# Context transposes and expert products placed later in TensorE's order

## The chip, the cores and the metric

One core of a Trainium2 chip (trn2) runs the whole kernel in one launch. The metric is device time in microseconds (us) from one execution; the number given for a kernel is the median of several.

## What is computed

The input is 32 samples of 114 tokens with 256 features each: 77 text tokens, one class token and 36 image patches. Two residual layers follow the embedding; both have 16 heads of width 16.

```python
h = concat([image_tokens(x), text_tokens(x_txt)], axis=1)      # 32 x 114 x 256
h = h + linear_attention(layernorm(h))                          # layer 1
h = h + mixture_attention(layernorm(h))                         # layer 2

def linear_attention(x):            # feature map elu + 1, causal, then @ wo
    ...
def _svd_moe(x, Wm, U, S, V, b, idx, gates):   # layer 2: q, k, v and the output
    main = einsum('bsd,od->bso', x, Wm)
    xvs = einsum('bsd,bkrd->bksr', x, V[idx]) * S[idx]
    expert = einsum('bkso,bk->bso', einsum('bksr,bkor->bkso', xvs, U[idx]), gates)
    return main + expert + b
def mixture_attention(x):           # top 2 of 8 experts for each sample, gates by softmax
    q, k, v = (_svd_moe(x, ...) for each)
    ctx = softmax(q @ k.T) @ v      # per head
    return _svd_moe(ctx, ...)       # output projection
```

All of it is in float32. So that a product runs at the faster of TensorE's float formats, most operands are kept as a high part and a low part of type fp32r, and one product is made as three (high by low, low by high, high by high). Here they are called split products. Others take plain fp32 operands: the expert products of q, k and v, the products with a head's probabilities, and every transpose.

## The kernel before

The samples are worked on in batches of four. Batches 0 to 7 are the samples in the linear layer, batches 8 to 15 the same samples in the mixture layer. The program is a software pipeline over 16 turns, one per batch g, and a turn has four blocks, one per sample s. In a turn the engines work at once on the attention of batch g, on the projections of batch g+1, on gates and transposed input of batch g+2 and on the output of batch g-1.

What each engine does, and in which order, is written out by hand in tables (`LINEAR_ORDER`, `MIXTURE_ORDER`, `BEFORE_LAST_ORDER`, `LAST_ORDER`), one list per engine. An entry is a step, a shift of the batch, and a sample or part. `MIXTURE_ORDER` serves turns 6 to 13, `BEFORE_LAST_ORDER` turn 14, `LAST_ORDER` turn 15. Steps of the other layer are skipped, so turns 6 and 7 run `MIXTURE_ORDER` with linear attention. Each engine runs its own list strictly in order, and the engines meet at semaphores only.

The steps that the change and the prediction speak of, in the order of one block on TensorE:

- `AV` (line 675): probabilities by values, 32 small products into bank psO. ScalarE's `AV` (line 854) then copies to `avT`.
- `S` (lines 614 and 596): the scores of the next sample. In the mixture layer it opens with a product (line 614) that puts minus the row maximum into psS; this one reads `mwide` and waits for it.
- `TN` (line 686): transposes of `avT` into psN. VectorE's `TN` divides by the sum and writes `ctxt` (line 1032).
- `OUT` (line 722, recorded at 540): output product of the linear layer, fp32. `OM` (recorded at 540): output product of the mixture layer, nine split products into psO. VectorE adds either to `hid` (line 1065).
- `M` (line 596, with k_half): scores turned about, whose maxima VectorE takes (`mtop`, line 973, then `mrow`, lines 977 and 979).
- `TC` (line 696): two fp32 transposes of `ctxt` into psN. In the mixture layer ScalarE's `TC` (line 864) makes `ctx_high` of it in two instructions, and VectorE's `TC` (line 1040) then `ctx_low` in two, waiting for both of ScalarE's. In the linear layer ScalarE's `TC` (line 860) makes `ctxT` and VectorE has nothing.
- The projections: `QK` (q in blocks 0, k in blocks 1, two parts each), `V` (block 2) and, for batch g+2, `XV` (block 3: three products with the experts' V). A mixture `QK` part is six split products and one expert product of 456 columns; a mixture `V` part is, for each of two samples, six split products and one expert product, 256 columns wide. ScalarE copies them to `q_full` and `k_full` (line 820) and `v_ext` (line 831), and VectorE scales the results of `XV` to `xvs` (line 1016). The second part (QK 1 or 3, V 1, XV 1 and 2) stands late in its block and is the one that the change deals with.
- `MT` (line 630): one transpose of `mrow`, from which VectorE's `MX` makes `mwide` (line 984). The sample's `S` comes right after the next `AV`.
- `XT` (line 550): in block 0, eight transposes of the normed input in two halves.

All of the projections, `MT` and `XT` share two PSUM banks called psA in turn (`ring_turns`): a step waits until the step that had its bank before has been read out. In a mixture turn `XT`'s first half comes into the bank of the second `QK` part, and its second half into the bank of `MT`, which is free once `mwide` is written. psN belongs to `TN` and `TC` in turn, psO to `AV`, `OUT` and `OM`.

In the four lists before the change `TC` stands between the output product and the second part of the projection on TensorE. ScalarE takes `TC` before it copies that part. VectorE takes `TC` behind the addition to `hid` and before `MX`.

Of the kernel before, what the change touches and what calls it, by code (L numbers as in the profile page):

```python
# [14 lines left out]
D = 256  # L15
# [10 lines left out]
T = TXT + IMG  # L26
G = 4
# [51 lines left out]
def is_mixture(g):  # L79
    return g >= NG  # L80
# [10 lines left out]
def blocks_of(g):  # L91
# [71 lines left out]
MIXTURE_ORDER = dict(  # L163
    pe=(
# [8 lines left out]
    ),  # L173
    act=(
# [4 lines left out]
    ),  # L179
    dve=(  # L180
# [8 lines left out]
    ),  # L189
    pool=(  # L190
        ("QM", 1, 0), ("QM", 1, 1), ("KM", 1, 0), ("KM", 1, 1), ("G", 2, 1), ("LN", 3), ("HB", 1),
# [3 lines left out]

BEFORE_LAST_ORDER = dict(
    pe=(
        ("AV", 0, 0), ("S", 0, 1), ("OV", -1), ("QK", 1, 0), ("TN", 0, 0), ("M", 0, 2), ("OM", -1, 0), ("TC", 0, 0),
        ("QK", 1, 1), ("MT", 0, 2),
        ("AV", 0, 1), ("S", 0, 2), ("QK", 1, 2), ("TN", 0, 1), ("M", 0, 3), ("OM", -1, 1), ("TC", 0, 1), ("QK", 1, 3),  # L200
        ("MT", 0, 3),
        ("AV", 0, 2), ("S", 0, 3), ("TN", 0, 2), ("V", 1, 0), ("M", 1, 0), ("OM", -1, 2), ("TC", 0, 2), ("MT", 1, 0),
        ("M", 1, 1), ("V", 1, 1),
# [1 line left out]
        ("M", 1, 3),  # L205
    ),
    act=(
# [4 lines left out]
    ),  # L212
# [77 lines left out]
def network(nc, A, k, out):  # L290

    with ExitStack() as c:
        def sb(name, shape, dt=F32):
            return c.enter_context(nc.sbuf_tensor(name, shape, dt))
# [13 lines left out]
        hid, ident, upper, lower, plain, u_w = (k[n] for n in ("hid", "ident", "upper", "lower", "plain", "uT"))  # L308
# [11 lines left out]
        cols = sb("cols", [128, NCOLS])  # L320
# [58 lines left out]
        xvs = [sb(f"xvs{n}", [128, GT]) for n in range(3)]  # L379
# [132 lines left out]
        with nc.Block() as block:  # L512

            @block.tensor
            def _(pe):
# [10 lines left out]
                def next_a(use, event_, g, n):  # L526
                    fill(("A", turns[use]), event_, g, n)
                    return ring(*use)

                def split_products(w, w_at, x, x_at, weights_stay):  # L530

                    wh, wl = upper[w][w_at], lower[w][w_at]
                    xh, xl = xnT[x][x_at], xnT_low[x][x_at]
                    pairs = ((wh, xl), (wl, xh), (wh, xh))
                    return list(pairs) if weights_stay else [(b, a) for a, b in pairs]

                def accumulate(ps, *products, first=True, last=True):

                    for n, (lhsT, rhs) in enumerate(products):
                        mm = nc.tensor.matmul(ps, lhsT, rhs, start=first and n == 0,  # L540
                                              stop=last and n == len(products) - 1)
                    return mm

                def XT(g):
# [9 lines left out]
                def QK(g, n):  # L554
                    mix = is_mixture(g)
                    ps = next_a(("QK", g, n, 0), full_ready if mix else qk_relu, g, n)
                    tensor, cc = divmod(n, KC)
                    name = "qk"[tensor]
                    if n == 0:
                        low_ready.wait(pe, g, KC - 1)  # L560
                        if g == 0:
                            pe.wait_ge(lin_lower, 3)
                    cols = slice(cc * 128, (cc + 1) * 128)
                    w = ("mT_" if mix else "lw_") + name
                    products = []
                    for kc in range(KC):
                        products += split_products(w, (slice(None), kc, cols), g % 2, (slice(None), kc), True)
                    if mix:
                        if cc == 0:
                            xvs_ready.wait(pe, g, tensor)  # L570
                        products.append((u_w[name][:, cols], xvs[tensor][:]))
                    accumulate(ps[:, 0:GT], *products).then_inc(qk_filled.sem, 1)

                def V(g, n):
                    mix = is_mixture(g)
                    ps = next_a(("V", g, n, 0), v_ready, g, n)
                    w = "mT_v" if mix else "lw_v"
                    if mix:
                        xvs_ready.wait(pe, g, 2)
                    for i in range(2):  # L580
                        cols = slice((2 * n + i) * T, (2 * n + i + 1) * T)
                        products = []
                        for kc in range(KC):
                            products += split_products(w, (slice(None), kc), g % 2, (slice(None), kc, cols), False)
                        if mix:
                            products.append((xvs[2][:, cols], u_w["v"][:]))
                        mm = accumulate(ps[0:T, i * D:(i + 1) * D], *products)
                    mm.then_inc(v_filled.sem, 1)

                def heads(g, s, stays, moves, filled, first):  # L590
# [42 lines left out]
                def G_(g, n):  # L633
                    if n == 0:
                        ps = next_a(("G", g, n, 0), h1_ready, g, 0)
                        pool_ready.wait(pe, g, KC - 1)
                        accumulate(ps[0:GH, 0:G], *((gw1T[:, kc], pooled[:, kc]) for kc in range(KC))
                                   ).then_inc(h1_filled.sem, 1)
                    elif n == 1:
                        ps = next_a(("G", g, n, 0), top_ready, g, 1)  # L640
                        h1_ready.wait(pe, g, 0)
                        nc.tensor.matmul(ps[0:G, 0:E], h1[:], gw2T[:], start=True, stop=True
                                         ).then_inc(lg_filled.sem, 1)
                    else:
                        ps = next_a(("G", g, n, 0), cT_ready, g, 3)
                        gate.wait(pe, g, 8)
                        nc.tensor.transpose(ps[:, 0:G], gwide[:].rearrange("p e r -> p (e r)"), ident[0:G, 0:G]
                                            ).then_inc(gt_filled.sem, 1)
# [138 lines left out]
                def EX(g, n):  # L787
# [4 lines left out]
                    for i in range(2):  # L792
# [7 lines left out]
                pe.wait_ge(two_ready, 2)  # L800
                accumulate(psO[0:2, 0:D], *((two[:, kc], wraw[:, kc]) for kc in range(PCH))).then_inc(wsum_filled, 1)
                run("pe", dict(EP=EP, ET=ET, EX=EX, XT=XT, QK=QK, V=V, S=S, M=M, MT=MT, G=G_, XV=XV, AV=AV, TN=TN,
                               TC=TC, OV=OV, OS=OS, OUT=OUT, OM=OM, PICK=PICK, WARM=WARM))

# [727 lines left out]
```

## Time and profile before

| what | before |
|---|---|
| median of 3 runs (lowest, highest) | 600.74 us (599.97, 600.87) |
| the profiled execution: its own time | 600.27 us |
| its span in the profile | 598.0 us |
| mean granted TensorE clock | 0.989 of full |
| busy: TensorE, its weight loads | 562.7 us (94%), 441.5 us (74%) |
| busy: VectorE, ScalarE, GpSimd | 419.5 us (70%), 259.9 us (43%), 241.7 us (40%) |

Times of instructions are counted from the span's start. A matmul is recorded longer than it holds the array, since one starts while the one before still drains: the distance between two starts is what it costs in a stream. Plain fp32 products are recorded as two matmuls. The views show both float formats as f32. Turn 6 lies at 205 to 246 us, turn 7 to 282 us, turn 8 to 323 us, turns 9 to 13 are 41 to 42 us each, turn 14 begins at about 529 us.

### The profile page before, as it was taken

What the parts mean: (1) busy time and instruction counts of PE and PEld (TensorE: products, weight loads), DVE (VectorE), ACT (ScalarE), POOL (GpSimd) and SP (SyncE); (2) the same over time, 40 slices, a digit from 0 to 9 for tenths busy, and PEclk for the clock granted to TensorE, in tenths of its full rate; (3) what the DMA queues carried; (4) which work ended last, traced back from release to release, by engine and by line L of the source; (5) the groups of instructions that cost most, each with busy time, mean ns of one, the idle gap of its engine ahead of it and who ended that gap; (6) DMA issues with size and microseconds to landing.
All of it is one profiled execution on the core that took longest, in us unless ns stands there. A gap on an engine that the chain in (4) does not pass through costs nothing.

```text
span 598.0 us, 14579 instructions
## 1 busy us (share of the span) xinstructions
PE 562.7 (94%) x6022; PEld 441.5 (74%) x6022; DVE 419.5 (70%) x1045; ACT 259.9 (43%) x511; POOL 241.7 (40%) x278
## 2 busy tenths in 40 slices
PE   6789989999999999999999999999999999999797
PEld 3577777877887877677677787787787877887576
DVE  7778898898797787558466667576475666574664
ACT  2354436355553553332644444535436335424342
POOL 5375437234170533255352552533334425516000
PEclk9889999999999999999999999999999999999999
DMA  8340622000000000000000001001010010010012
GB/s 306 108 152 2 185 104 73 1 12 10 1 11 2 1 2 1 2 1 1 3 2 1 2 2 32 2 2 32 2 33 1 1 34 1 1 32 2 2 33 63
DMA packets 10605, 18.81 MB, mean 31 GB/s; under 512 B 1902, under 2 KB 7966, under 8 KB 10541
## 3 DMA queue, kind: packets, MB, share of 16 engines
q1 hardware_dynamic: 9819, 17.80, 8.8%
q8 instruction: 48, 0.79, 0.5%
q0 software_dynamic: 672, 0.05, 0.2%
q14 instruction: 16, 0.13, 0.1%
q10 hardware_dynamic: 50, 0.04, 0.0%
HBM read 12.94 MB, written 3.74 MB: 28 GB/s over the span
## 4 chain that ended last, share of the span: by engine, by line
PE 82%; DVE 12%; ACT 3%; DMA 1%; issue 1%; SPq 0%; POOL 0%; DVEq 0%
PE psA L540 38%; PE psS L596 14%; PE psO L675 9%; PE psO L540 8%; PE psN L686 4%; DVE mtop L973 3%; PE psN L696 2%; PE psS L614 2%; DVE probs L965 2%; PE psA L550 2%; PE psA L630 1%; ACT q_full L820 1%; DMA hid<-z 1%; DVE ctxt L1032 1%; DMA wraw<-in_w_proj 1%
## 5 line engine op out<-in xcount | busy, mean ns | idle before, releaser
L1252 POOL TENSOR_SCALAR q_half<-q_full,parity 128x456 f32<-128x456 f32 x62 | 88.9, 1444 | 102.5 <-ACT q_full L820 90.2
L973 DVE TENSOR_REDUCE mtop<-psS 114x8 f32<-114x912 f32 x64 | 67.9, 1102 | 10.9 <-PE psS L596 10.7
L965 DVE TENSOR_TENSOR probs<-psS,mask 114x912 f32<-114x912 f32 x64 | 67.7, 1099 | 8.3 <-PE psS L596 8.2
L854 ACT ACTIVATE avT<-psO 128x456 f32<-128x456 f32 x64 | 35.2, 551 | 70.7 <-PE psO L675 70.7
L840 ACT ACTIVATE probs<-psS 114x912 f32<-114x912 f32 x64 | 56.1, 929 | 21.1 <-PE psS L596 21.1
L596 PE MATMUL psS<-q_half,k_full 32*114 32x228 f32 x1024 | 64.2, 361 | 0.3 <-DVE k_full L958 0.3
L675 PE MATMUL psO<-probs,v_ext 114*32 114x114 f32 x2048 | 63.2, 264 | 0.0
L1252 POOL TENSOR_SCALAR k_half<-k_full,parity 128x456 f32<-128x456 f32 x32 | 45.2, 1423 | 41.3 <-ACT k_full L820 41.3
L675 PEld LDWEIGHTS psO<-probs,v_ext 114*32 114x32 f32 x2048 | 47.5, 109 | 16.1 <-issue 12.8
L596 PEld LDWEIGHTS psS<-q_half,k_full 32*114 32x114 f32 x1024 | 46.2, 172 | 6.0 <-issue 2.9
L1244 POOL TENSOR_TENSOR rstd<-ve,nhalf 114x4 f32<-114x4 f32 x16 | 16.7, 1045 | 80.7 <-DVE mneg L952 70.4
L864 ACT ACTIVATE ctx_high<-psN,cols 128x114 fp32r<-128x114 f32 x64 | 19.3, 352 | 56.7 <-PE psN L696 56.7
L686 PE MATMUL psN<-ident,avT 128*114 128x128 f32 x256 | 38.9, 274 | 2.7 <-ACT avT L854 2.7
L1030 DVE RECIPROCAL rden<-psN 114x16 f32<-114x16 f32 x32 | 8.1, 254 | 47.3 <-PE psN L686 47.3
L686 PEld LDWEIGHTS psN<-ident,avT 128*114 128x114 f32 x256 | 29.8, 134 | 10.4 <-issue 7.5
L831 ACT ACTIVATE v_ext<-psA 114x512 f32<-114x512 f32 x32 | 19.1, 596 | 41.2 <-PE psA L540 41.2
L871 ACT ACTIVATE xn<-hid,shiftn,rstd 114x256 f32<-114x256 f32 x62 | 32.1, 590 | 4.6 <-POOL shiftn L1246 4.6
L596 PE MATMUL psS<-k_half,q_full 32*114 32x228 f32 x512 | 33.3, 373 | 0.4
L540 PE MATMUL psO<-lw_o,ctxT 128*114 128x256 f32 x128 | 32.9, 380 | 0.0
L826 ACT ACTIVATE expo<-psA 128x456 f32<-128x456 f32 x32 | 17.5, 547 | 30.5 <-PE psA L540 30.5
L993 DVE TENSOR_TENSOR xnT_low<-psA,xnT 128x456 fp32r<-128x456 f32 x32 | 19.8, 628 | 14.1 <-ACT xnT L812 13.6
L1032 DVE TENSOR_TENSOR ctxt<-psN,rden 114x256 f32<-114x256 f32 x64 | 27.1, 424 | 2.2
(258 smaller groups left out, 1402.3 us busy)
## 6 DMA issues: line engine op xcount, KB each, us to landing
xin<-in_xin SPq DMA_DIRECT2D x9, 896.0 KB, 5.9
out<-hid SPq DMA_DIRECT2D x7, 308.0 KB
hid<-z SPq DMA_DIRECT2D x9, 128.0 KB, 2.7
out<-hid SPq DMA_DIRECT2D x7, 144.0 KB
wraw<-in_w_proj SPq DMA_DIRECT2D x2, 384.0 KB, 3.6
rows<-in_rows SPq DMA_DIRECT2D x1, 512.0 KB, 6.3
gath<-in_coeff,idx POOLq DMA_INDIRECT x20, 3.5
out<-hid SPq DMA_DIRECT2D x4, 77.0 KB
```

What stands on the lines that cost most here:

```text
L540: mm = nc.tensor.matmul(ps, lhsT, rhs, start=first and n == 0, stop=last and n == len(products) - 1)
L596: mm = nc.tensor.matmul(psS[0:T, r, 2 * cc * T:2 * (cc + 1) * T].rearrange("p (a t) -> p a t", a=2), full[stays][g % 2][rows, cc, cols], h ...
L675: mm = nc.tensor.matmul(psO[VW * (h % 4):VW * (h % 4 + 1), (h // 4) * T:(h // 4 + 1) * T], v_ext[g % 2][:, s, h], probs[s % 2][:, r * SLOT ...
L686: mm = nc.tensor.transpose(psN[0:T, n * 128:(n + 1) * 128], avT[:, n], ident[:])
L840: nc.scalar.activation(of_pair(probs[s % 2], p), pair(p), ACT.Exp).then_inc(probs_ready.of(g).sem, 1)
L854: nc.scalar.activation(avT[:].rearrange("p g t -> p (g t)"), psO[:, 0:GT], ACT.Copy).then_inc(avT_ready.sem, 1)
L871: nc.scalar.activation(xn[:, s], hid[:, sample(g, s)], ACT.Identity, bias=shiftn[:, s:s + 1], scale=rstd[:, s:s + 1]).then_inc(xn_ready.se ...
L965: nc.vector.tensor_tensor(of_pair(probs[s % 2], p), pair(p), mask[:].unsqueeze(1).unsqueeze(1).broadcast_to([T, 2, SLOTS, T]), ALU.mult).t ...
L973: nc.vector.tensor_reduce(mtop[s][:, 2 * p:2 * p + 2], pair(p), AX.X, ALU.max).then_inc(max_done.sem, 1)
L993: nc.vector.tensor_tensor(xnT_low[g % 2][:, kc], ps[:, 0:GT], xnT[g % 2][:, kc].bitcast(F32), ALU.subtract).then_inc(low_ready.sem, 1)
L1032: nc.vector.tensor_tensor(ctxt[:], ps[:, :, 0:HD], rden[:].unsqueeze(2).broadcast_to([T, HEADS, HD]), ALU.mult).then_inc(ctx_ready.sem, 1)
L1252: ins = nc.gpsimd.tensor_scalar(half[tensor][g % 2][:, cc, par], full[tensor][g % 2][:, cc], parity[:, par:par + 1], None, ALU.mult)
```

## The change

Three things are changed; the arithmetic stays the same.

1. `MIXTURE_ORDER`, in all four blocks on TensorE: `TC` moves behind the second part of the projection, and comes just before `MT` (in block 3 behind `XV` 1 and 2). `BEFORE_LAST_ORDER`: the same in blocks 0 and 1.
2. The other engines' lists follow. On ScalarE `TC` comes behind the copy of the second part in blocks 0 to 2 of `MIXTURE_ORDER` (in block 2 behind the gates' exponential too) and in blocks 0 and 1 of `BEFORE_LAST_ORDER`. On VectorE it comes behind `XV` 1 and 2 in block 3; elsewhere VectorE's lists stay.
3. The mixture's `V` makes the split products of both samples first and then both expert products, with one opening of the bank for the two.

```diff
 MIXTURE_ORDER = dict(
     pe=(
...
-        ("OM", -1, 1), ("TC", 0, 1), ("QK", 1, 3), ("MT", 0, 3),
+        ("OM", -1, 1), ("QK", 1, 3), ("TC", 0, 1), ("MT", 0, 3),
...
-                def accumulate(ps, *products, first=True, last=True):
+                def accumulate(ps, *products, first=True, last=True, shared=False):
 
                     for n, (lhsT, rhs) in enumerate(products):
                         mm = nc.tensor.matmul(ps, lhsT, rhs, start=first and n == 0,
-                                              stop=last and n == len(products) - 1)
+                                              stop=last and n == len(products) - 1, skip_group_check=shared)
                     return mm
...
-                        if mix:
-                            products.append((xvs[2][:, cols], u_w["v"][:]))
-                        mm = accumulate(ps[0:T, i * D:(i + 1) * D], *products)
+                        mm = accumulate(ps[0:T, i * D:(i + 1) * D], *products, first=not (mix and i), last=not mix, shared=mix)
+                    for i in range(2 if mix else 0):
+                        cols = slice((2 * n + i) * T, (2 * n + i + 1) * T)
+                        mm = accumulate(ps[0:T, i * D:(i + 1) * D], (xvs[2][:, cols], u_w["v"][:]), first=False, shared=True)
                     mm.then_inc(v_filled.sem, 1)
```

How the tables move the instructions is seen at three places. First TensorE, block 1 of turn 9. The listing starts at the last product of `OM` (psO); the psA products are QK 3, of k. Before:

```order
L540 MATMUL psO<-uT_o_upper,xvo_high 114x256
L696 MATMUL psN<-ident,ctxt 128x114 x2
L540 MATMUL psA<-xnT_low,mT_k_upper 128x456
L540 MATMUL psA<-xnT,mT_k_lower 128x456
L540 MATMUL psA<-xnT,mT_k_upper 128x456
L540 MATMUL psA<-xnT_low,mT_k_upper 128x456
L540 MATMUL psA<-xnT,mT_k_lower 128x456
L540 MATMUL psA<-xnT,mT_k_upper 128x456
L540 MATMUL psA<-xvs,uT_k 128x456
L630 MATMUL psA<-ident,mrow 128x114
L675 MATMUL psO<-probs,v_ext 32x114 x16
L614 MATMUL psS<-mwide,ones 114x456 x4
```

And changed:

```order
L540 MATMUL psO<-uT_o_upper,xvo_high 114x256
L540 MATMUL psA<-xnT_low,mT_k_upper 128x456
L540 MATMUL psA<-xnT,mT_k_lower 128x456
L540 MATMUL psA<-xnT,mT_k_upper 128x456
L540 MATMUL psA<-xnT_low,mT_k_upper 128x456
L540 MATMUL psA<-xnT,mT_k_lower 128x456
L540 MATMUL psA<-xnT,mT_k_upper 128x456
L540 MATMUL psA<-xvs,uT_k 128x456
L697 MATMUL psN<-ident,ctxt 128x114 x2
L631 MATMUL psA<-ident,mrow 128x114
L676 MATMUL psO<-probs,v_ext 32x114 x16
L615 MATMUL psS<-mwide,ones 114x456 x4
```

The two context transposes (psN) have moved past the seven products of QK 3, and now only `MT` (psA from mrow) and `AV` (psO from probs) stand between them and the product with `mwide`.

Second ScalarE, the same block. The copies to k_full are of QK 2 and QK 3, the h is the gates', ctx_high is `TC`. Before:

```order
L820 ACTIVATE k_full<-psA,cols 128x456
L846 ACTIVATE h<-psA,gb 64x4
L864 ACTIVATE ctx_high<-psN,cols 128x114 x2
L820 ACTIVATE k_full<-psA,cols 128x456
L854 ACTIVATE avT<-psO 128x456
```

And changed:

```order
L821 ACTIVATE k_full<-psA,cols 128x456
L847 ACTIVATE h<-psA,gb 64x4
L821 ACTIVATE k_full<-psA,cols 128x456
L865 ACTIVATE ctx_high<-psN,cols 128x114 x2
L855 ACTIVATE avT<-psO 128x456
```

The pair for ctx_high now comes behind the copy of QK 3.

Third VectorE, block 3 of turn 9, the one place where its list changes. The addition to hid belongs to `OM`, xvs to `XV` 1 and 2, ctx_low to `TC`, mwide to `MX`, and xvo to the next turn's output. Before:

```order
L1065 TENSOR_TENSOR hid<-psO,hid 114x256
L1040 SCALAR_TENSOR_TENSOR ctx_low<-psN,cols,ctx_high 128x114 x2
L1016 TENSOR_TENSOR xvs<-psA,cT 128x456 x2
L984 TENSOR_TENSOR mwide<-psA,minus_slot 128x456
L1047 TENSOR_TENSOR xvo_high<-psA,cT 128x456
L1055 SCALAR_TENSOR_TENSOR xvo_low<-psA,cT,xvo_high 128x114 x4
```

And changed:

```order
L1066 TENSOR_TENSOR hid<-psO,hid 114x256
L1017 TENSOR_TENSOR xvs<-psA,cT 128x456 x2
L1041 SCALAR_TENSOR_TENSOR ctx_low<-psN,cols,ctx_high 128x114 x2
L985 TENSOR_TENSOR mwide<-psA,minus_slot 128x456
L1048 TENSOR_TENSOR xvo_high<-psA,cT 128x456
L1056 SCALAR_TENSOR_TENSOR xvo_low<-psA,cT,xvo_high 128x114 x4
```

The pair for ctx_low has moved behind the two xvs. It still stands ahead of mwide, as it does in every other block, where VectorE's order is as it was.

## Rows read from the trace of the kernel before

**Rows 1.** The page, part 4: the chain that ended last, by engine.

```profile
PE 82%; DVE 12%; ACT 3%; DMA 1%; issue 1%; SPq 0%; POOL 0%; DVEq 0%
```

**Rows 2.** Timeline of turn 9, block 1: start us, us, engine line op out<-in xcount [idle].

```profile
341.15 0.36 PE L696 MATMUL psN<-ident,ctxt 114*128 114x114 f32 x2
...
341.28 0.45 PE L540 MATMUL psA<-xnT_low,mT_k_upper 128*128 128x456 f32 x1
...
341.55 0.60 ACT L864 ACTIVATE ctx_high<-psN,cols 128x114 fp32r<-128x114 f32 x2 [2.54 <-PE psN L696]
341.57 0.37 PE L540 MATMUL psA<-xnT,mT_k_lower 128*128 128x456 f32 x1
...
342.89 0.57 DVE L1040 SCALAR_TENSOR_TENSOR ctx_low<-psN,cols,ctx_high 128x114 fp32r<-128x114 f32 x2
...
343.38 0.26 PE L630 MATMUL psA<-ident,mrow 114*128 114x114 f32 x1
...
343.58 0.64 ACT L820 ACTIVATE k_full<-psA,cols 128x456 f32<-128x456 f32 x1 [1.44 <-PE psA L540]
343.68 0.63 DVE L984 TENSOR_TENSOR mwide<-psA,minus_slot 128x456 fp32r<-128x456 f32 x1 [0.22 <-PE psA L630]
...
344.49 0.47 PE L614 MATMUL psS<-mwide,ones 32*114 32x456 f32 x4
```

**Rows 3.** Timeline, ScalarE alone: a key copy and what follows it.

```profile
298.75 0.64 ACT L820 ACTIVATE k_full<-psA,cols 128x456 f32<-128x456 f32 x1 [0.45 <-PE psA L540]
299.29 0.24 ACT L846 ACTIVATE h<-psA,gb 64x4 f32<-64x4 f32 x1
```

**Rows 4.** Timeline of turn 9, block 0.

```profile
329.79 0.36 PE L696 MATMUL psN<-ident,ctxt 114*128 114x114 f32 x2
...
332.01 0.26 PE L630 MATMUL psA<-ident,mrow 114*128 114x114 f32 x1
...
332.90 1.00 PE L550 MATMUL psA<-ident,xn 114*128 114x114 f32 x8 [0.63 <-ACT q_full L820]
...
333.83 0.99 PE L675 MATMUL psO<-probs,v_ext 114*32 114x114 f32 x32
```

**Rows 5.** Timeline of turn 9, block 3.

```profile
359.71 0.36 PE L696 MATMUL psN<-ident,ctxt 114*128 114x114 f32 x2
...
361.45 0.57 DVE L1040 SCALAR_TENSOR_TENSOR ctx_low<-psN,cols,ctx_high 128x114 fp32r<-128x114 f32 x2
...
361.94 1.29 DVE L1016 TENSOR_TENSOR xvs<-psA,cT 128x456 f32<-128x456 f32 x2
...
363.15 0.62 DVE L984 TENSOR_TENSOR mwide<-psA,minus_slot 128x456 fp32r<-128x456 f32 x1
...
363.93 0.47 PE L614 MATMUL psS<-mwide,ones 32*114 32x456 f32 x4
```

**Rows 6.** Timeline of turn 8, block 1.

```profile
300.52 0.41 PE L696 MATMUL psN<-ident,ctxt 114*128 114x114 f32 x2
...
304.45 0.47 PE L614 MATMUL psS<-mwide,ones 32*114 32x456 f32 x4
```

**Rows 7.** Timeline, TensorE alone: inside a value product of turn 9.

```profile
351.73 0.59 PE L540 MATMUL psA<-uT_v,xvs 128*114 128x256 f32 x2
...
352.28 0.28 PE L540 MATMUL psA<-mT_v_lower,xnT 128*114 128x256 f32 x1
```

**Rows 8.** Timeline, TensorE alone, turn 6, block 3.

```profile
241.15 0.81 PE L540 MATMUL psO<-lw_o,ctxT 128*114 128x256 f32 x3
243.00 0.41 PE L696 MATMUL psN<-ident,ctxt 114*128 114x114 f32 x2 [1.04 <-DVE ctxt L1032]
```

**Rows 9.** Tile ctxt, 205 to 282 us: who waited for it (us, times).

```profile
  PE psN L696: 2.1, 4
```

**Rows 10.** Windows: us, busy of PE, PEld, DVE, ACT, POOL, granted clock, DMA, GB/s.

```profile
22.00:30.00 8.00, 6.31 (x22) 4.46 (x23) 5.56 (x24) 3.36 (x7) 2.46 (x4) 0.70 0.48 146
...
205.00:246.00 41.00, 37.79 (x422) 30.04 (x425) 31.02 (x78) 16.85 (x37) 10.70 (x17) 1.00 0.01 2
```

More of the change, by code:

```diff
@@ L197 @@
     pe=(
-        ("AV", 0, 0), ("S", 0, 1), ("OV", -1), ("QK", 1, 0), ("TN", 0, 0), ("M", 0, 2), ("OM", -1, 0), ("TC", 0, 0),
-        ("QK", 1, 1), ("MT", 0, 2),
-        ("AV", 0, 1), ("S", 0, 2), ("QK", 1, 2), ("TN", 0, 1), ("M", 0, 3), ("OM", -1, 1), ("TC", 0, 1), ("QK", 1, 3),
+        ("AV", 0, 0), ("S", 0, 1), ("OV", -1), ("QK", 1, 0), ("TN", 0, 0), ("M", 0, 2), ("OM", -1, 0), ("QK", 1, 1),
+        ("TC", 0, 0), ("MT", 0, 2),
+        ("AV", 0, 1), ("S", 0, 2), ("QK", 1, 2), ("TN", 0, 1), ("M", 0, 3), ("OM", -1, 1), ("QK", 1, 3), ("TC", 0, 1),
         ("MT", 0, 3),
```

18 rows, old and new, of tables (act, dve, pe) are left out of this document.

## The prediction

> **What bounds the kernel now.** I first read the chain that ended last: 82% of the span lies on TensorE and 12% on VectorE [rows 1]. What the change saves or adds on TensorE in the mixture turns therefore counts in full, unless TensorE waits there anyway. Then I read the timeline of one block at a time. In turn 9, block 1 [rows 2], TensorE runs without a gap from `TC` (341.15) over the six split and one expert product to `MT` (343.38), `AV` and the product with `mwide` (344.49). Beside it the other engines run a relay: ScalarE makes `ctx_high` (341.55), VectorE `ctx_low` (342.89), then `mwide` (343.68 to 344.31), and the product that reads `mwide` starts 0.18 us after that. The reader is to see that this product has almost no slack, and that `ctx_low` stands ahead of `mwide` in VectorE's strict order. Today the relay up to `ctx_low` hides behind the projection's products, since `TC` comes before them. Last I read the linear turns 6 and 7, where `TC` does wait, for `ctxt` [rows 8, 9].
>
> **Formats.** `TC` and the expert products are fp32 among split products, and each return to a split product could cost something. The change removes such a return in 20 blocks of turns 9 to 13 and in 2 of turn 14, and one in each of the 16 `V` parts. The trace prices it. From `TC` to the second split product are 0.42 us [rows 2]; two transposes at 0.10 and one split product at 0.21 make 0.41. The transposes' 0.10 is bounded above by `XT`, eight in 0.93 us up to `AV` [rows 4]. I take 0.02 for a return behind a transpose: less than the rows' rounding can tell, and nearest to what they leave. Inside `V`, from the expert product to the second split product after it are 0.55 us [rows 7]. Four passes of 256 columns at 2.4 GHz are 0.43, a split product 0.12, so nothing is left. The three changed parts of the order save 22 x 0.02 = 0.4 us, and `V` saves 0. The upper end for a return is 0.08: the first split product after `TC` has its successor 0.29 behind it (341.28 to 341.57) instead of 0.21 [rows 2]. By it 38 returns would give 3.0 us. The lower end is zero. I take the first reading because it covers transposes and split product together, and a record that begins early cannot fool it. Part 3 of the change then costs and saves nothing; both expert products still come before the one signal to ScalarE.
>
> **The relay after the change.** Now `TC` follows the projection's part, with only `MT` and `AV` behind it as cover. From `TC`'s start, step by step:
>
> - the copy to k_full (or q_full) starts 0.20 after the part's last product, as now (343.38 to 343.58) [rows 2]. `ctx_high` is queued behind it, and ScalarE takes the next instruction 0.54 later [rows 3]. `TC`'s own result would have been there at 0.40 (341.15 to 341.55) [rows 2], so the copy decides;
> - both `ctx_high` 0.60 [rows 2]; hand-over to VectorE 0.05, a guess between 0 and the 0.16 of the next hand-over but one;
> - both `ctx_low` 0.49 until VectorE's next instruction starts (361.45 to 361.94); `mwide` 0.62; hand-over to TensorE 0.16 (363.77 to 363.93) [rows 5].
>
> That is 0.20 + 0.54 + 0.60 + 0.05 + 0.49 + 0.62 + 0.16 = 2.66 us. The cover is `TC` 0.20, and `MT` to the product 1.11 (343.38 to 344.49) [rows 2], in all 1.31. TensorE will stand still for 1.35 us before the product with `mwide`, and everything is behind it in TensorE's queue.
>
> **The sum by blocks.** The part of QK itself takes 2.23 - 0.20 - 0.02 = 2.01 us [rows 2].
>
> - Turns 9 to 13, block 1: now 3.34 from `TC` to the product, then 2.01 + 2.66 = 4.67, so +1.33. Block 2 is the same with `V`, whose copy is some 0.04 shorter: +1.29.
> - Block 0: `XT` stands between `MT` and `AV`. Its second half needs `MT`'s bank, which `mwide` frees, so the relay ends there. That half starts four transposes after 332.90, at 333.29, and `AV` 0.54 later [rows 4]. Now 329.79 to 333.83 is 4.04, then 2.01 + 2.66 + 0.54 = 5.21: +1.17. The wait of 0.63 on `q_full` [rows 4] disappears in it.
> - Block 3: two `XV`, 12 x 0.207 = 2.48, then `TC`. ScalarE is free, so `ctx_high` starts 0.40 after `TC`: 2.48 + 0.40 + 0.60 + 0.05 + 0.49 + 0.62 + 0.16 = 4.80, against 4.22 now (359.71 to 363.93) [rows 5]: +0.58.
> - One such turn is +4.37, five are +21.9.
> - Turn 8 has no `OM`, VectorE is late with `mrow`, and part of the new wait falls into an old one. Block 1 takes 3.93 now [rows 6] and would take 4.67 and about 0.06 for the change of tiling before the first product: +0.8. I take that for three blocks and nothing for block 3: +2.4 (bounds: 0 and the 4.4 of a later turn).
> - Turn 14 has two moved blocks without `XT`, so both are of block 1's kind: 2 x 1.33 = +2.7.
>
> **The linear turns gain.** Moved behind the projection, `TC` no longer waits for `ctxt`, and `ctxT` is needed a block later only. The recorded waits sum to 2.1 us in four places [rows 9]. An fp32 product is recorded 0.17 longer than it holds the engine, and two more places have a short gap of that kind; six times 0.17 and these gaps make 3.4 us (the longest is 1.04 + 0.17) [rows 8, 9]. I take 3.4, with 2.1 and 4.2 as ends. There is no `mwide` behind VectorE's linear `TC`, so nothing is lost; in block 2 and 3 of turn 7 and in turn 15 I expect no difference.
>
> The sum is 21.9 + 2.4 + 2.7 - 3.4 = +23.6 (the 0.4 for formats is inside the blocks' terms). The profiled execution took 600.27, of which 598.0 is the span; it becomes 623.9. The median of the runs lies 0.47 above it, so I predict **624.3**.
>
> **Rivals.**
>
> 1. *The cover suffices and the kernel is faster.* If the relay were 1.31 us or less from `TC`, no block would stall. What would be left are the linear turns (-3.4), the returns (-0.4) and in block 0 of five turns 0.2 each, with `TC` inside the wait on `q_full`: 600.74 - 4.8 = 595.9. For it speaks that GpSimd and VectorE have idle time in every block; against it that idle time is no use to a relay of single instructions, of which 0.54 + 0.60 + 0.49 + 0.62 alone are 2.25. Chance 0.06.
> 2. *Block 0 does not stall*, `XT` then covers the relay. It saves 1.17 + 0.2 in five turns and 0.8 in turn 8: 616.6. Against it stands the turn of the two banks. Chance 0.07.
> 3. *The linear gain is lost*: the next step of these turns waits as long for a bank or for VectorE. 627.7. VectorE is busy 31 of 41 us there [rows 10], so this is possible. Chance 0.07.
> 4. *The clock falls.* Early on a stretch of 8 us had a mean of 0.70 of full clock, part of it at 1.2 GHz instead of 2.4, and lost 2.4 us so; turn 6, with waits up to 1.2 us, stayed at 1.00 [rows 10]. If each of 25 stalls brought such a stretch, the time would be 624 + 60 = 684. The Trainium skill (TensorE: Matmul & The Clock Gate, "HAM oscillation — how this bites in real kernels") says that gaps which recur between bursts of products can put the array back to half rate every time. By that rule this rival would come true; the trace disagrees so far, as the gaps of turn 6 recur and the clock held at 1.00. Chance 0.02.
> 5. *It does nothing*, since the lists do not change what the engines do: 600.7. The listings show the moves, so 0.01.
>
> **How the numbers follow.** The forecast keeps 0.77. What this kernel's measurement can tell from no change is about 0.2%, 1.2 us. Slower has the forecast, rivals 2, 3 and 4: 0.93. Faster is rival 1: 0.06. Same is 0.01. The range takes in rivals 2 and 3 and the ends of the terms: the hand-over (0.1 in some 22 blocks is 2), turn 8 (2), the linear gain (1): 616 to 629.
>
> **What would show it.** In the changed profile, a wait of 1.2 to 1.4 us on VectorE's `mwide` before the product of line 615 in blocks 1 and 2 of turns 9 to 13 and twice in turn 14; in block 0 the same before the second half of `XT`; 0.8 to 1 in block 3. `ctx_high` directly behind the copies. No more waits on `ctxt` before `TC`. Turns 9 to 13 about 45.7 us long instead of 41.3. The granted clock stays at 1.00. I am wrong if `mwide` is written before `AV` ends, if turn 6 and 7 are as long as now, or if `V` becomes shorter by more than 0.1 us per part.

## The result and the profile after

The changed kernel takes 624.96 us, the median of four runs (623.83 to 628.94); the kernel before took 600.54 beside it (599.97 to 600.87). The ratio is 1.042 [1.038, 1.046]: the kernel is slower by 4%. The profiled execution took 625.78 with a span of 623.6, so the span grew by 25.6 us. First the page's busy times, its row of the granted clock and its chain that ended last, of the changed kernel:

```profile
PE 563.1 (90%) x6022; PEld 444.8 (71%) x6022; DVE 422.3 (68%) x1045; ACT 257.7 (41%) x511; POOL 242.7 (39%) x278
...
PEclk9799999999999999999998999998999999999999
...
PE 74%; DVE 12%; ACT 6%; POOL 3%; DMA 2%; issue 2%; DVEq 0%; POOLq 0%; ACTq 0%
```

TensorE is busy for 563.1 us where it was 562.7, with as many instructions, and its part of the chain fell from 82% to 74% [rows 1]. The time is not work but waiting. What ScalarE and GpSimd hold of the chain grew from 3% to 9%.

The waits of TensorE from 270 to 575 us, which is from the end of turn 7 to block 1 of turn 14 (line, bank, what it waited for, us in total, times, longest):

```profile
PE psS L615 <- DVE mwide L985: 20.4, 19, 1.3
PE psA L550 <- DVE mwide L985: 6.2, 6, 1.0
PE psA L550 <- ACT q_full L821: 2.2, 5, 0.4
PE psA L631 <- DVE mrow L980: 1.7, 3, 1.1
PE psA L631 <- DVE xvs L1017: 1.3, 2, 1.0
```

The same window of the kernel before, where it reaches into turn 15:

```profile
PE psA L630 <- DVE mrow L979: 3.2, 4, 1.3
PE psA L550 <- ACT q_full L820: 3.2, 5, 0.6
PE psA L630 <- DVE xvs L1016: 1.9, 2, 1.1
PE psN L686 <- ACT avT L854: 1.2, 1, 1.2
```

Nothing waited for `mwide` there. Nineteen products with `mwide` and six halves of `XT` now do, 26.6 us in all. The chain that ended last shows the relay that they wait for, piece by piece. It is followed here through block 1 of turn 10 (start us, us, what):

```profile
388.19 2.02 PE psA L540 x8
390.21 0.02 issue
390.23 0.64 ACT k_full L821
390.87 0.50 ACT ctx_high L865 x2
391.37 0.03 issue
391.40 0.58 DVE ctx_low L1041 x2
391.98 0.55 DVE mwide L985
392.53 0.14 issue
392.67 0.43 PE psS L615
```

The reader is to see that between the two TensorE pieces the chain runs for 2.46 us over ScalarE and VectorE and touches TensorE nowhere. Before, the product with `mwide` came 1.11 after `MT` [rows 2]; now it comes 2.44 after it (`MT` starts at 390.23, as the copy does).

In block 0 the relay ends at `XT`. Timeline of turn 10, block 0, changed kernel (start us, us, engine line op out<-in xcount [idle before]):

```profile
377.63 0.36 PE L697 MATMUL psN<-ident,ctxt 114*128 114x114 f32 x2
...
377.83 0.26 PE L631 MATMUL psA<-ident,mrow 114*128 114x114 f32 x1
377.83 0.64 ACT L821 ACTIVATE q_full<-psA,bias_qs 128x456 f32<-128x456 f32 x1 [2.06 <-PE psA L540]
378.37 0.60 ACT L865 ACTIVATE ctx_high<-psN,cols 128x114 fp32r<-128x114 f32 x2
...
378.53 0.61 PE L550 MATMUL psA<-ident,xn 114*128 114x114 f32 x4 [0.44 <-ACT q_full L821]
...
379.00 0.58 DVE L1041 SCALAR_TENSOR_TENSOR ctx_low<-psN,cols,ctx_high 128x114 fp32r<-128x114 f32 x2 [1.55 <-ACT ctx_high L865]
...
379.50 0.62 DVE L985 TENSOR_TENSOR mwide<-psA,minus_slot 128x456 fp32r<-128x456 f32 x1
...
380.18 0.61 PE L550 MATMUL psA<-ident,xn 114*128 114x114 f32 x4 [1.04 <-DVE mwide L985]
...
380.71 0.70 PE L676 MATMUL psO<-probs,v_ext 114*32 114x114 f32 x20
```

`XT`'s first half waits 0.44 for `q_full`; its second half 1.04 for `mwide`, whose bank it takes over. Before, it waited 0.63 once [rows 4].

The two traces are compared best by the distances between the first products with `mwide` of successive blocks. Each distance is read between two starts, in us; the last column is the difference.

| stretch | before | after | difference |
|---|---|---|---|
| a write of `ctxt` ahead of turn 6 to the first product with `mwide` (turn 7, block 3) | 84.27 | 80.13 | -4.14 |
| turn 8, blocks 0, 1, 2, 3 | 10.91, 9.18, 9.11, 9.04 | 11.77, 10.00, 10.12, 9.03 | +2.68 |
| turns 9 to 13, undisturbed: blocks 0, 1, 2, 3 | 12.15, 9.74, 9.92, 9.52 | 13.18, 11.03, 11.19, 10.07 | +1.03, +1.29, +1.27, +0.55 |
| turns 9 to 13, all as they were | 206.66 | 230.88 | +24.22 |
| turn 14, blocks 0 and 1 | 10.50, 9.28 | 11.82, 10.60 | +2.64 |

With 0.25 of a later start and -0.03 at the end this is the 25.6 us. Five undisturbed turns would give 5 x 4.14 = 20.7. What is over comes from two places. Turns 9 and 11 last 47.1 us instead of 45.5, 3.2 us together. Block 2 of turn 13 is 0.24 longer than in the others. The windows show what happened in turns 9 and 11 (us, busy of PE, PEld, DVE, ACT, POOL, granted clock, DMA share, GB/s); the first two are turns 9 and 10, the others four microseconds each of the two long turns, 9 and 11:

```profile
321.37:368.45 47.08, 42.17 (x439) 33.29 (x440) 26.94 (x69) 18.53 (x35) 17.45 (x20) 0.96 0.04 11
368.45:413.93 45.48, 40.58 (x441) 32.28 (x441) 26.94 (x69) 18.34 (x34) 17.46 (x20) 1.00 0.04 12
334.00:338.00 4.00, 4.00 (x51) 2.87 (x41) 1.31 (x3) 1.63 (x3) 0.32 (x1) 0.57 0.02 4
426.00:430.00 4.00, 4.00 (x56) 2.88 (x55) 1.84 (x4) 1.10 (x3) 0.86 (x1) 0.57 0.00 0
```

Twice the granted clock fell to 1.2 GHz for a short stretch, which lies over the end of block 0 and the start of block 1, just behind `XT`'s wait of 1.04. The same products took longer there: in the short windows TensorE has no gap at all and does less. Each fall cost 1.6 us.

### The profile page after: what moved, and what is told of

Same layout as the page of the kernel before. It is cut to its first block, busy times and chain, and to the rows that moved or that the text cites. A ratio compares the mean times of both kernels' runs of the same rounds, so it can differ in the third digit from the quotient of the medians.

```text
span 623.6 us, 14579 instructions
## 1 busy us (share of the span) xinstructions
PE 563.1 (90%) x6022; PEld 444.8 (71%) x6022; DVE 422.3 (68%) x1045; ACT 257.7 (41%) x511; POOL 242.7 (39%) x278
## 4 chain that ended last, share of the span: by engine, by line
PE 74%; DVE 12%; ACT 6%; POOL 3%; DMA 2%; issue 2%; DVEq 0%; POOLq 0%; ACTq 0%
PE psA L540 36%; PE psS L597 14%; PE psO L540 8%; PE psO L676 6%; PE psN L687 4%; PE psS L615 2%; DVE ctx_low L1041 2%; DVE mwide L985 2%; ACT ctx_high L865 2%; DVE mtop L974 2%; POOL gath L1294 2%; PE psA L550 1%; PE psN L697 1%; DMA gath<-in_coeff,idx 1%; ACT q_full L821 1%
## 5 line engine op out<-in xcount | busy, mean ns | idle before, releaser
L597 PE MATMUL psS<-q_half,k_full 32*114 32x228 f32 x1024 | 66.1, 368 | 0.8 <-POOL q_half L1253 0.8
L597 PEld LDWEIGHTS psS<-q_half,k_full 32*114 32x114 f32 x1024 | 48.3, 177 | 6.2 <-issue 3.3
L1041 DVE SCALAR_TENSOR_TENSOR ctx_low<-psN,cols,ctx_high 128x114 fp32r<-128x114 f32 x64 | 18.5, 331 | 31.3 <-ACT ctx_high L865 31.3
L615 PE MATMUL psS<-mwide,ones 32*114 32x456 f32 x128 | 15.6, 470 | 20.5 <-DVE mwide L985 20.4
```

The costliest lines, as they stand in the source:

```text
L597: mm = nc.tensor.matmul(psS[0:T, r, 2 * cc * T:2 * (cc + 1) * T].rearrange("p (a t) -> p a t", a=2), full[stays][g % 2][rows, cc, cols], h ...
L1041: nc.vector.scalar_tensor_tensor(ctx_low[:, kc, cols], psN[:, kc * T:(kc + 1) * T], col("bias_v", kc), ctx_high[:, kc, cols].bitcast(F32), ...
```

## The experiments

### The relay's order on VectorE: e2_mwide_first

The theory was that the loss is one relay, and that it binds only because `ctx_low` is ahead of `mwide` in VectorE's list. The experiment keeps every move of the change and puts `MX` before `TC` there, in all four blocks of `MIXTURE_ORDER` and two of `BEFORE_LAST_ORDER`. Here and in the diffs of tables below, one place stands for all, and entries that stay are left out:

```diff
-("OM", -1, 1), ("TC", 0, 1), ("QK", 1, 3), ("MX", 0, 3),
+("OM", -1, 1), ("QK", 1, 3), ("MX", 0, 3), ("TC", 0, 1),
```

> The changed kernel, but on VectorE MX (mwide) is taken ahead of TC (ctx_low) in turns 6 to 14 wherever the change moved TC. Theory of the relay (the loss is only that mwide is queued behind ctx_low): every stall before the product with mwide and before XT's second half goes, what stays is the gain of turns 6 and 7 (3.9), the returns (0.4), TC inside XT's wait (1.0) and in block 3 the earlier xvs (0.4 a turn): 593 to 596 us, ratio 0.990. Rival (TC's late place itself costs, through psN, ctx_high, the next turn's output or the formats): it stays above 610.

It took 593.92 us, ratio 0.990 [0.988, 0.992]. A turn is 40.86 us (11.93, 9.72, 9.90, 9.31). No product waits for `mwide`, and a half of `XT` does so once, for 0.2 us. So the transposes' place is not what costs; VectorE's order is. Turn 13 is an exception: its block 2 takes 11.22 instead of 9.90. Timeline of that place in e2:

```profile
509.72 2.35 POOL L1286 TENSOR_TENSOR hid<-hid,rows 114x1024 f32<-114x1024 f32 x1
...
509.82 2.28 DVE L980 TENSOR_TENSOR mrow<-mtop,mrow 114x16 f32<-114x16 f32 x1
...
512.25 0.29 PE L631 MATMUL psA<-ident,mrow 114*128 114x114 f32 x1 [1.11 <-DVE mrow L980]
```

A subtraction on 114x16 elements that elsewhere takes 0.17 takes 2.28 here. It begins 0.10 after GpSimd's addition to `hid` (step `HB`), and ends 0.03 after it. The two meet because of the change: it puts the gates' exponential ahead of `TC` in ScalarE's block 2, GpSimd's gates start with it, and `HB` stands behind them. From the block's first product with `mwide` the exponential now starts after 4.36 us instead of 7.20, and `HB` after 7.53 instead of 10.39.

### The value parts alone: e1_value_parts_only

The kernel before with part 3 of the change alone (the two pieces of `accumulate` and `V` of the diff, no table touched).

> The kernel before with only the new order inside V: both samples' split products first, then both expert products. Theory (a return from fp32 to split products costs nothing behind an expert product): 600.5 us, ratio 1.000, and the two V parts of a turn as long as before. Rival (each return costs the 0.08 us that the first record seems to be longer): 16 returns less, 1.3 us less, 599.2, ratio 0.998.

It took 599.57 beside 599.85, ratio 0.9991 [0.9981, 1.0000]. The rival's 1.3 us less lies just outside that interval. In the trace a `V` part from its first product to the next step is 2.37 us (345.34 to 347.71), against 2.38 before (345.79 to 348.17), and a turn 41.30 against 41.33. The counterpart is e8_values_as_before: e2 with `V` as it was before.

```diff
...
+                        if mix:
+                            products.append((xvs[2][:, cols], u_w["v"][:]))
+                        mm = accumulate(ps[0:T, i * D:(i + 1) * D], *products)
```

> The kernel with mwide first, but V in its old order, so beside it and e7 the price of V's order is read a second time. Theory (it is worth 0.01 to 0.04 us in each of 16 parts): 0.2 to 0.6 us more than with mwide first, 594.1 to 594.5. Rival (0): 593.9.

594.78, ratio 0.9909 [0.9893, 0.9926], with turns of 40.89 against e2's 40.86. By both traces the new order of `V` gives some 0.03 us a turn, which the ratios can't tell from nothing.

### The copy ahead or behind: e3_context_copy_first

ScalarE keeps `TC` ahead of the copy of the second part, as before the change; all else is the change.

```diff
-("QK", 1, 2), ("G", 2, 0), ("QK", 1, 3), ("TC", 0, 1),
+("QK", 1, 2), ("G", 2, 0), ("TC", 0, 1), ("QK", 1, 3),
```

> The changed kernel, but on ScalarE TC (ctx_high) keeps its old place ahead of the copy of the second part. Theory of the relay: it starts 0.40 us after TC instead of 0.74, so blocks 0, 1 and 2 are 0.34 shorter each, in some 20 blocks: 6.8 us less than the changed kernel, 617 to 618.5 us, ratio to before 1.03. Rival (VectorE alone sets the stall, ScalarE's place is of no account): 624 to 625 as the changed kernel.

617.88, ratio 1.030 [1.028, 1.032]. Blocks 0 to 2 take 12.85, 10.72 and 10.90, each some 0.3 less than in the changed kernel, and block 3, where no copy stands ahead, 10.07 in both. This measures the relay's first link: `ctx_high` starts 0.40 after `TC` instead of 0.74. The other 1.0 us of blocks 1 and 2, and 0.7 of block 0, stay.

### The linear turns alone: e4_turns_6_7_only

The kernel before, with the changed `MIXTURE_ORDER` (named `MOVED_ORDER`) for turns 6 and 7 only.

```diff
-    return (LINEAR_ORDER if i < NG - 2 else MIXTURE_ORDER)[engine]
+    return (LINEAR_ORDER if i < NG - 2 else MOVED_ORDER if i < NG else MIXTURE_ORDER)[engine]
```

> The kernel before with the new order in turns 6 and 7 alone (linear attention), V as before. Theory (TC waits there for ctxt on the path, and the projection covers it): turns 6 and 7 are 3.4 to 3.9 us shorter and nothing else changes: 596.6 to 597.1 us, ratio 0.994. Rival (the next step waits instead): 600.5.

595.78, ratio 0.993 [0.991, 0.994], so 4.1 us are gained by the medians (595.78 beside 599.85); the later turns are as before (41.32).

### One block at a time: e5_block_0_only, e6_block_3_only

The kernel before, and from turn 8 to 13 the changed order in block 0 alone (e5) or in block 3 alone (e6). For e5:

```diff
-        ("OM", -1, 0), ("TC", 0, 0), ("QK", 1, 1), ("MT", 0, 2), ("XT", 2),
+        ("OM", -1, 0), ("QK", 1, 1), ("TC", 0, 0), ("MT", 0, 2), ("XT", 2),
```

> The kernel before, with TC moved behind QK 1 in block 0 of turns 8 to 13 alone (TensorE and ScalarE), V as before. Theory (XT's second half waits for MT's bank and so for mwide): turn 8's block +0.9, five blocks +1.04 to +1.17 each, 6 to 6.8 us slower, ratio 1.011. Rival 2 of the prediction (XT covers the relay): 0.2 us faster a block, 599 to 600, ratio 0.998.

> The kernel before, with TC moved behind XV 2 in block 3 of turns 8 to 13 alone (TensorE and VectorE). Theory: +0.55 a block in turns 9 to 13, nothing in turn 8: 2.8 us slower, ratio 1.0047. Rival (the earlier xvs, which lets MT start sooner, gives back the whole stall): 600 to 600.5, ratio 1.000.

e6 took 603.36, ratio 1.0056 [1.0042, 1.0069]. Its block 3 is 10.08, +0.56 in each of five turns, and nothing changed in turn 8. This is what was expected.

e5 took 608.66, ratio 1.0135 [1.0119, 1.0150]: 8.7 us more, where I expected 6 to 6.8. Its blocks 0 are longer by 0.85 in turn 8 and by 1.03 in turns 11 to 13, in all 6.0. But turns 9 and 10 take 43.98 and 43.94 instead of 42.35, 3.2 us more in this profile. Windows of e5, same columns as above:

```profile
336.00:340.00 4.00, 4.00 (x55) 2.85 (x54) 1.72 (x4) 1.22 (x3) 0.74 (x1) 0.57 0.02 4
340.00:344.00 4.00, 4.00 (x33) 2.72 (x33) 0.71 (x3) 2.42 (x4) 1.17 (x1) 1.00 0.00 0
```

The falls come back, at the same place, although block 0 is all that was changed. The stall there is 1.0 us long, and TensorE is busy before and after it.

### Are the stalls behind the falls? e9_stalls_filled, e10_changed_again

e9 is the changed kernel with products of no use before the waits: four before `XT`'s second half in turns 9 to 13, five before the product with `mwide` at the end of blocks 1 and 2. They write to psS, which the next product opens anew, so the output stays what it is. e10 is the changed kernel once more, on the same chip.

```diff
+                        if kc == 1 and g > NG + 2:
+                            keep_busy(4)
...
+                        if s in (3, 0) and NG < g < LAST:
+                            keep_busy(5)
                         mwide_ready.wait(pe, g, s)
```

> The changed kernel, with products of no use put into TensorE's stalls: five of 456 columns before the product with mwide in the blocks 1 and 2 that stall, four before XT's second half in turns 9 to 13, about 1.0 and 0.8 us each, all within the waits of 1.2 to 1.3 and 1.0. Theory of the clock (the changed kernel's granted clock falls to 1.2 GHz for single stretches because of the stalls, two such stretches cost 3.2 us in its profile, and their number differs from run to run): no fall in turns 8 to 14, every run near 622, highest below 624, spread under 1.5 us. Rival (the falls have nothing to do with the stalls): a spread of 624 to 629 as in the changed kernel.

> The changed kernel once more, beside the filled one on the same chip. Theory of the clock: single runs lie 1.6 us apart or multiples of it, from 622 (no fall) over 623.8 (one) to 629 (four), mean clock 0.992 to 0.981. Rival: all within 1 us of each other, as the kernel before.

e10 took 624.00 (622.24 to 626.93), ratio 1.040 [1.038, 1.043], with one fall in its profile, in block 0 of turn 10 (47.10 us against 45.5). Its five runs took 622.24, 623.76, 624.00, 624.21 and 626.93, which is near steps of 1.6 us and not within 1 us of each other, as its rival had it. e9 took 622.86 (622.08 to 624.46), 1.039 [1.037, 1.040]. Window of e9 over the turns of the mixture:

```profile
318.00:575.00 257.00, 245.74 (x2554) 192.33 (x2552) 148.81 (x369) 102.79 (x189) 99.72 (x107) 1.00 0.03 11
```

The clock held at 1.00 with most of the stalls filled. Still, the highest run was to be below 624 and the spread below 1.5; they are 624.46 and 2.4, against 4.7 in e10, and the two intervals overlap. One thing hides part of the difference: in block 2 of turn 13 `mrow` is late, nothing waits for `mwide`, and the five products come on top; that block takes 12.45 in e9 and 11.43 in the changed kernel. The profiles speak for the stalls as the cause, one profile each. So does e6, which has these stalls in block 3 alone and no fall in its profile. Of e3, where `XT` waits once in block 0, for up to 1.1 us, and not twice, the profile has no fall either. But that run took 616.18 us and the three others 617.75 to 618.41, longer by about what one fall costs, and no trace shows whether they had one. So the cause is likely but not shown, and which stalls it takes stays open.

### Better than both: e7_gates_after_values, e11_bias_before_gates

e7 and e11 both build on e2 and deal with what is left in turn 13, block 2. e7 moves ScalarE's gate step in block 2 behind the copy of `V`, so that GpSimd gets to `HB` later:

```diff
-("V", 1, 0), ("G", 2, 1), ("V", 1, 1), ("TC", 0, 2),
+("V", 1, 0), ("V", 1, 1), ("G", 2, 1), ("TC", 0, 2),
```

> The kernel with mwide first, and on ScalarE the gates' exponential in block 2 behind the copy of V 1 again. In the profile with mwide first, GpSimd's addition of 2.35 us to hid in turn 13 begins earlier than before, and VectorE's small subtraction for mrow beside it takes 2.28 us in place of 0.17: 1.3 us in one block. Theory (the two cannot run at once on SBUF, the order on ScalarE brought them together): the subtraction takes 0.17 us again and the kernel 1.3 us less than with mwide first, 592.6, ratio 0.988. Rival (the slow subtraction has another cause): 593.9, ratio 0.990.

It missed: 606.00, ratio 1.010 [1.008, 1.012]. The collision is gone (block 2 of turn 13 is 9.89), but block 3 takes 10.75 instead of 9.31. (The three runs without a profile took 605.90 to 606.32, the profiled one 603.96; no trace shows what the other 2 us are.) The waits of TensorE in e7 name the cause, the transpose of the gates at the head of block 3:

```profile
PE psA L648 <- POOL gwide L1281: 10.9, 8, 1.7
```

GpSimd's gates are a chain of small operations of some 2.7 us (506.90 to 509.64 in e2) that starts at ScalarE's exponential. In e7 the exponential has to wait for `V` 1's products too. It starts 9.28 us after the block's first product with `mwide`, 4.9 later than in e2 and 2.1 later than in the kernel before, where it stood ahead of that copy as well (so the "again" of the expectation is wrong). The gates have less slack than that. e11 leaves the exponential where e2 has it and puts `HB` ahead of the gates in GpSimd's list:

```diff
-("KM", 1, 1), ("G", 2, 1), ("LN", 3), ("HB", 1),
+("KM", 1, 1), ("HB", 1), ("G", 2, 1), ("LN", 3),
```

> The kernel with mwide first, and on GpSimd the addition of the output bias to hid (HB) taken before the gates of the block instead of after them, so that it runs while VectorE has nothing that reads and writes SBUF alone. Theory (the slow subtraction in turn 13 is this addition beside it; the gates have time to spare): turn 13's block 2 is 9.9 us again instead of 11.2, the other turns keep 40.9 and TensorE does not wait for gwide: 592.6 us, ratio 0.988. Rival (the gates come too late, as in the run with the exponential behind V 1): turns of 42 us, above 598.

It took 592.03 us, ratio 0.987 [0.986, 0.989], 1.3% faster than the kernel before. Timeline of e11, turn 10, block 1, and as the last row VectorE in block 2 of turn 13:

```profile
378.87 0.36 PE L697 MATMUL psN<-ident,ctxt 114*128 114x114 f32 x2
...
379.06 0.26 PE L631 MATMUL psA<-ident,mrow 114*128 114x114 f32 x1
...
379.25 0.99 PE L676 MATMUL psO<-probs,v_ext 114*32 114x114 f32 x32
379.36 0.63 DVE L985 TENSOR_TENSOR mwide<-psA,minus_slot 128x456 fp32r<-128x456 f32 x1 [0.67 <-PE psA L631]
379.61 0.59 ACT L865 ACTIVATE ctx_high<-psN,cols 128x114 fp32r<-128x114 f32 x2
...
380.17 0.48 PE L615 MATMUL psS<-mwide,ones 32*114 32x456 f32 x4
...
510.31 0.18 DVE L980 TENSOR_TENSOR mrow<-mtop,mrow 114x16 f32<-114x16 f32 x1
```

`mwide` starts 0.30 after `MT` and no longer waits for ScalarE; the product that reads it starts 1.11 after `MT`, without a wait. The subtraction is back at 0.18, and all five turns take 40.8 us. At the start of turn 8 another 0.7 us is gained, which was in no expectation: the first two products with `mwide` lie 9.29 apart, in e2 10.00.

## Why the prediction was right or wrong

The forecast of slower, by the relay, held, and its sum came out at 624.3 against a median of 624.96. That it came so near is partly luck: without falls of the clock, which the forecast had excluded, the profiled execution would have taken about 622.6 (625.78 less 3.2). Step by step, some terms were off and one statement was wrong.

- **The relay.** Forecast 2.66 us from `TC` to the product in block 1; measured 392.67 - 390.03 = 2.64. Blocks 1 and 2 gained 1.29 and 1.27 (forecast 1.33 and 1.29), block 3 0.55 (0.58; in e6 0.56). e2 shows that this is the cause: one exchange in VectorE's list takes all of it away. e3 shows the link of the copy to be worth 0.3 of it.
- **Block 0** is +1.03, not +1.17. The hand-over from `mwide` to TensorE was costed at 0.16 as for the product behind it. `XT` started 0.06 after `mwide`'s recorded end (380.12 to 380.18). That is 0.10 of the 0.14 that were too much in each of five blocks.
- **Turn 8** is +2.68, forecast 2.4: 0.86, 0.82 and 1.01 for three blocks, where I had 0.8 for each, and nothing for block 3, as forecast.
- **Turn 14** is +2.64, forecast 2.7.
- **The linear turns** gave 4.1 in the trace and as much in e4, forecast 3.4. I summed the waits for `ctxt` and left out those behind them. Before, the second half of `XT` waited 0.69 for `relu` in turn 6 and 0.34 for `q_full` in turn 7, and the gates' transpose 0.24. These are the waits of the changed kernel in the same stretch, 205 to 282 us:

```profile
PE psA L631 <- DVE xvs L1017: 1.0, 1, 1.0
PE psA L550 <- ACT xn L872: 0.4, 1, 0.4
PE psA L550 <- ACT relu L828: 0.2, 1, 0.2
```

  The first was there before too (1.06). The others fell by 0.67 net, and 3.4 + 0.7 is the 4.1; no run measures the 3.4 by itself. Rival 3, that this gain is lost, did not come true.
- **Formats.** Nothing inside `V` agrees with e1 and e8 to within 0.03 us a turn. The 0.02 for a return behind a transpose agrees with e2, whose blocks 1 and 2 are 0.02 shorter than before each (9.72 and 9.90 instead of 9.74 and 9.92). The upper end of 0.08 for a return, 3.0 us for all, is excluded.
- **The clock.** This step failed. I wrote that the granted clock stays at 1.00 and gave its fall a chance of 0.02. It fell, though not behind each of 25 stalls and not for 2.4 us each: twice in the profile shown, once in e10's and twice in e5's, 1.6 us each time. My argument was that turn 6 had waits up to 1.2 us and held its clock [rows 10]. But turn 6 has few such waits with long stretches between them, and block 0 of the changed kernel has two within 2 us, in every turn. Whether this is the difference was not tried by itself. The Trainium skill (TensorE: Matmul & The Clock Gate, "HAM oscillation — how this bites in real kernels") tells of a kernel in which waits for DMA, longer than the bursts of products between them, bring the array to half rate with every burst. The trace agrees in part: falls recur, but in 1 or 2 of five turns, and the gaps here are 0.4 to 1.3 us, in all 4.9 of a turn's 45.48. So the prediction's "By that rule this rival would come true" does not follow from that case.
- **`mrow` beside `HB`** was in no term. It adds 0.24 in the changed kernel, as most of it takes the place of the relay's stall, and 1.3 in e2.

The total is closer than its terms. The sum for the profiled execution was 23.6 us and the span grew by 25.6. I had 1.2 too much in the blocks of turns 9 to 14 (0.7 in block 0, 0.3 in blocks 1 and 2, 0.2 in block 3 and turn 14) and 0.7 too little gain in the linear turns. Against these 1.9 us stand 3.9 that were missing: 3.2 for the clock, 0.24 for the collision, 0.3 in turn 8 and 0.2 of start and end.

## What to carry to other kernels

When a step is moved on one engine, follow its result through the strict lists of the others, and ask which urgent instruction stands behind its consumer there. Here the late step was not the loss itself: the same move, with `mwide` let past the consumer on VectorE, turned +4% into -1%. A small move of another step (e7's on ScalarE, 606.00 us instead of some 594) needs the same look at the chain behind it.

## What the hardware showed that I had not expected

**Falls of the clock with TensorE nearly always busy.** In turn 9 TensorE was busy for 42.17 of 47.08 us, and its clock fell to half, at the end of block 0. All five falls in three profiles began there. In the profiles of the kernel before and of all other runs no fall is seen between the first 40 us and the kernel's last ten. The run times scatter with it: 623.8 to 628.9 and 622.2 to 626.9 for the changed kernel, the longest of each with the lowest mean granted clock (0.981 and 0.982, the others 0.987 to 0.992). The kernel before took 599.3 to 600.5 on the same chip as the latter, on another one 599.2 to 601.9.

**A small VectorE operation can be held up for the whole of a GpSimd one.** The subtraction on 114x16 took 2.28 us beside an addition on 114x1024 of 2.35 us, and 0.17 or 0.18 without it (e11). VectorE's addition to `hid` from psO, which reads only one operand outside PSUM, took its usual 0.41 in the midst of such an addition (e2, at the end of turn 7):

```profile
272.60 2.35 POOL L1286 TENSOR_TENSOR hid<-hid,rows 114x1024 f32<-114x1024 f32 x1
...
273.47 0.41 DVE L1066 TENSOR_TENSOR hid<-psO,hid 114x256 f32<-114x256 f32 x1
```

The Trainium skill (SBUF — State Buffer, "Who interferes with whom") says that a VectorE instruction with two inputs in SBUF contends with a GpSimd instruction that reads SBUF, over a pair of ports that one holds alone. The trace agrees: the subtraction, which reads two tiles in SBUF, ends 0.03 us after the addition does.
